# Function tables loaded by hand, and three layer norms joined to the stage ahead of them

**Trace summary.** How to read it: one execution, slowest core, us unless ns; L and a number is a source line. 1 busy time by engine, 2 the same in 40 slices (tenths; PEclk the granted TensorE clock), 3 DMA queues, 4 the chain that set the end, 5 groups by cost and what they waited for, 6 DMA issues and landing times. The chain is left out here.

```text
span 1628.7 us, 22347 instructions
## 1 busy us (share of the span) xinstructions
PE 1176.3 (72%) x8632; PEld 796.5 (49%) x8632; DVE 942.1 (58%) x1539; ACT 633.9 (39%) x1192; POOL 693.9 (43%) x607
## 2 busy tenths in 40 slices
PE   3225869965588688667888896788888658747764
PEld 2114648854465477533555554633333337534554
DVE  1775953322665211247999996459889839336222
ACT  4004123314277344251444445145565550326221
POOL 0016522331244266234566655229777817121162
PEclk8557999987689799878999999579899979959998
DMA  3911011010001355303000000001111118000242
GB/s 109 365 58 46 1 47 36 25 59 18 1 21 35 105 174 163 98 0 130 3 2 2 2 2 2 1 1 78 78 78 78 78 77 346 26 19 14 65 124 90
DMA packets 49581, 107.99 MB, mean 66 GB/s; under 512 B 6147, under 2 KB 35715, under 8 KB 44326
## 3 DMA queue, kind: packets, MB, share of 16 engines
q1 hardware_dynamic: 38838, 74.65, 12.9%
q0 software_dynamic: 10640, 31.93, 5.8%
HBM read 75.92 MB, written 40.32 MB: 71 GB/s over the span
## 5 line engine op out<-in xcount | busy, mean ns | idle before, releaser
L2018 ACT ACTIVATE work<-banks 128x384 f32<-128x384 f32 x256 | 104.9, 496 | 114.2 <-PE banks L1973 114.0
L359 POOL DMA_INDIRECT slots<-work,slot_of x80 | 78.3, 979 | 157.4 <-SPq L389 68.8
L2053 DVE TENSOR_REDUCE work<-banks 128x3 f32<-128x384 f32 x256 | 124.5, 550 | 22.9 <-PE banks L1950 22.0
L1338 PE MATMUL banks<-work 128*128 128x256 f32 x296 | 78.9, 414 | 40.2 <-DMA work<-in_l_rows,work 39.1
L2040 DVE SCALAR_TENSOR_TENSOR work<-work,const 128x512 f32<-128x512 f32 x128 | 96.1, 792 | 7.3 <-ACT work L2018 7.3
L2079 POOL TENSOR_TENSOR work<-big_b,const 128x256 f32<-128x256 f32 x64 | 51.2, 804 | 100.5 <-PE banks L1973 100.5
L1430 POOL DMA_INDIRECT choice_out<-work x74 | 71.7, 969 | 49.5 <-DVE work L1401 30.0
L2564 POOL TENSOR_TENSOR work<-work 128x2048 f32<-128x2048 f32 x16 | 72.7, 4544 | 27.8 <-DVE work L2530 27.8
L1338 PEld LDWEIGHTS banks<-work 128*128 128x128 f32 x296 | 57.6, 205 | 53.1 <-issue 33.0
L1140 DVE TENSOR_TENSOR work<-work,banks 128x384 f32<-128x384 f32 x64 | 31.2, 488 | 86.9 <-PE banks L1075 74.7
L1157 POOL DMA_INDIRECT choice_out<-work x40 | 38.3, 959 | 92.2 <-DVE work L1132 82.4
(11 more groups left out here) (453 smaller groups left out, 3182.0 us busy)
## 6 DMA issues: line engine op xcount, KB each, us to landing
combine<-big_b SPq DMA_DIRECT2D x16, 1024.0 KB, 3.8
big_a<-combine SPq DMA_DIRECT2D x12, 1024.0 KB, 6.9
work<-choice_out SPq DMA_DIRECT2D x20, 256.0 KB, 4.4
work<-slots SPq DMA_DIRECT2D x37, 130.0 KB, 3.4
big_a<-in_expert_w SPq DMA_DIRECT2D x1, 4096.0 KB, 15.0
big_b<-combine SPq DMA_DIRECT2D x4, 1024.0 KB, 6.8
slots<-in_empty SPq DMA_DIRECT2D x1, 2990.0 KB, 27.9
slots<-in_empty SPq DMA_DIRECT2D x1, 2600.0 KB, 11.0
```

What stands on the lines that cost most here:

```text
L359: return pool.indirect_dma_start(core.dram[f"slots{layer}"], bass.IndirectOffsetOnAxis(ap=core.slot_of[:, n:n + 1], axis=0), core.rows_sen ...
L1338: pe.matmul(pair(m)[:, h, :], lhsT=w1[:, m % RING, h, :], rhs=x_t[:, m % 2, :], start=True, stop=True).then_inc(in_ready, 1)
L2018: act.activation(pt[:, w % P_RING, g, :], ps[:, banks_of["turned", n], 0:W3], ACT.Exp).then_inc(exp_ready, 1)
L2053: dve.tensor_reduce(m[:, j, g, :], ps[:, banks_of["score", n], 0:W3].rearrange("p (a k) -> p a k", a=3), AX.X, ALU.max, negate=True).then_ ...
```

**Timings so far.**

| what | value |
|---|---|
| median of 3 runs | 1629.31 us (1627.63 to 1633.74) |
| the profiled execution, its own time | 1630.52 us |
| span of its profile | 1628.7 us |
| busy: PE, DVE, POOL, ACT | 1176.3, 942.1, 693.9, 633.9 us |
| mean granted TensorE clock | 0.862 of full speed |
| L327 Square of a chunk of a norm, mean | 630 ns |
| L330 Ln of a chunk, mean | 597 ns |
| table loads outside the norm, one each | lines 258, 445, 451, 462, 605, 1116, 1381, 2236, 2469, 2667, 2737, 2807, 1228 |
| last step of layer 0 on DVE (line 1149) begins, lasts | 374.35 us, 0.69 us |
| last step of layer 2 on DVE (line 2676) begins, lasts | 1407.94 us, 0.43 us |
| first matmul of the router after the norm (line 775): layer 1, layer 3 | 399.53 us, 1431.43 us |

**Task.**

```
for layer in 0..3:
    xn = _layernorm(x, axis=-1)            # mean 0, variance 1 over 128 features, eps 1e-5
    s  = attn[layer](xn)                   # 0: selective scan, 1: squared attention, 2: differential attention, 3: batch norm + softmax
    g  = silu(ffn[layer](xn))              # 0, 1, 3: routed experts; 2: soft slots
    x  = x + s * g
```

**Modification.** The norms ahead of layers 1, 2 and 3 lose their own block; their steps are placed between the last steps of the stage ahead of them (in the endings of the routed experts, the gathered experts and the soft slots). The norm of layer 0 and the one of the slots stay blocks of their own, with squares and roots now interleaved. The two uses of Sqrt and a reciprocal (lines 2237 and 2737) become Ln and Exp.

```diff
+LOG_AND_EXP, SILU_AND_TANH = 6, 18
+def load_functions(core, act, which):
+    act.add_instruction(mybir.InstLoadActFuncSet(name=core.nc.get_next_instruction_name(), act_func_set_id=which))
+class Norm:
...
+    def square(self, act, c):
+        act.wait_ge(self.centred, c + 1)
+        if c >= 2:
+            act.wait_ge(self.var_ready, c - 1)
+        act.activation(self.sq[:, c % 2], self.cen[:, self.chunks[c]], ACT.Square).then_inc(self.sq_ready, 1)
...
+    def inverse_root(self, act, c):
+        bank = self.core.ps[:, self.var_banks[c % 2], :]
+        act.wait_ge(self.var_ready, c + 1)
+        if c >= 2:
+            act.wait_ge(self.norm_ready, c - 1)
+        act.activation(self.inv[:, c % 2], bank, ACT.Ln, bias=LN_EPS).then_inc(self.log_ready, 1)
+        act.wait_ge(self.log_ready, c + 1)
+        act.activation(self.inv[:, c % 2], self.inv[:, c % 2], ACT.Exp, scale=-0.5).then_inc(self.inv_ready, 1)
...
 def norm(core, name, src, dst, tanh=False):
...
+            load_functions(core, act, LOG_AND_EXP)
+            n.square(act, 0)
+            n.square(act, 1)
+            n.inverse_root(act, 0)
+            n.square(act, 2)
+            n.inverse_root(act, 1)
+            n.square(act, 3)
+            n.inverse_root(act, 2)
+            n.inverse_root(act, 3)
+            if tanh:
+                load_functions(core, act, SILU_AND_TANH)
...
+class Ending:
+    def mean(self, pe, c):
+        pe.wait_ge(self.x_ready, c + 1)
+        self.after.mean(pe, c)
+    def tensor(self, pe, add_choices):
+        for c in range(2):
+            add_choices(pe, c)
...
+        self.mean(pe, 0)
+        add_choices(pe, 2)
+        self.mean(pe, 1)
+        add_choices(pe, 3)
+        self.after.variance(pe, 0)
+        self.mean(pe, 2)
+        self.after.variance(pe, 1)
+        self.mean(pe, 3)
+        self.after.variance(pe, 2)
+        self.after.variance(pe, 3)
+    def scalar(self, act):
...
+        self.gate(act, 0)
+        self.gate(act, 1)
+        self.gate(act, 2)
+        self.after.square(act, 0)
+        self.gate(act, 3)
+        load_functions(self.core, act, LOG_AND_EXP)
+        self.after.square(act, 1)
+        self.after.inverse_root(act, 0)
+        self.after.square(act, 2)
+        self.after.inverse_root(act, 1)
+        self.after.square(act, 3)
+        self.after.inverse_root(act, 2)
+        self.after.inverse_root(act, 3)
...
 def slots_out(core, factor, out_y, weights_loaded, after):
+                if w >= 4 and w % 2 == 0:
+                    mean((w - 4) // 2)
+            n.variance(pe, 0)
+            mean(2)
+            n.variance(pe, 1)
+            mean(3)
+            n.variance(pe, 2)
+            n.variance(pe, 3)
...
-        routed_experts(core)
+        routed_experts(core, "n1")
         core.end_layer()
-        norm(core, "n1", core.x, core.xn)
...
-        gathered_experts(core, 1)
+        gathered_experts(core, 1, "n2")
         core.end_layer()
-        norm(core, "n2", core.x, core.xn)
...
-        norm(core, "n3", core.x, core.xn)
```

More of the change, by code:

```diff
@@ L281, in load_rest @@
         sp.dma_start(d[f"slots{n}"], d["empty"][0:TILES[n] * TILE]).then_inc(L[f"slots{n}"], 16)
-def norm(core, name, src, dst, tanh=False):
[L289 to L294, removed]
+def load_functions(core, act, which):
+    act.add_instruction(mybir.InstLoadActFuncSet(name=core.nc.get_next_instruction_name(), act_func_set_id=which))
@@ new lines, with __init__, centre, variance @@
+class Norm:
+    SCRATCH = TOK + 4 * TW
+    def __init__(self, core, name, src, dst, scratch, mean_banks, var_banks):
+        self.core, self.src, self.dst = core, src, dst
+        self.cen = scratch[:, 0:TOK]
+        self.sq = scratch[:, TOK:TOK + 2 * TW].rearrange("p (a t) -> p a t", a=2)
+        self.inv = scratch[:, TOK + 2 * TW:TOK + 4 * TW].rearrange("p (a t) -> p a t", a=2)
+        self.mean_banks, self.var_banks = mean_banks, var_banks
+        (self.mean_ready, self.centred, self.sq_ready, self.var_ready, self.log_ready, self.inv_ready, self.norm_ready) = (
+            core.sem(f"{name}_{n}") for n in ("mean", "centred", "sq", "var", "log", "inv", "norm"))
+        self.chunks = [slice(c * TW, (c + 1) * TW) for c in range(TURNS)]
+    def mean(self, pe, c):
+        bank = self.core.ps[:, self.mean_banks[c % 2], :]
+        if c >= 2:
+            pe.wait_ge(self.centred, c - 1)
+        pe.matmul(bank, lhsT=self.core.c("mean"), rhs=self.src[:, self.chunks[c]], start=True, stop=True).then_inc(self.mean_ready, 1)
+    def centre(self, dve, c):
+        bank = self.core.ps[:, self.mean_banks[c % 2], :]
+        dve.wait_ge(self.mean_ready, c + 1)
+        dve.tensor_tensor(self.cen[:, self.chunks[c]], self.src[:, self.chunks[c]], bank, ALU.subtract).then_inc(self.centred, 1)
+    def square(self, act, c):
[3 more added lines that the diff above has]
+        act.activation(self.sq[:, c % 2], self.cen[:, self.chunks[c]], ACT.Square).then_inc(self.sq_ready, 1)
+    def variance(self, pe, c):
+        bank = self.core.ps[:, self.var_banks[c % 2], :]
+        pe.wait_ge(self.sq_ready, c + 1)
+        if c >= 2:
+            pe.wait_ge(self.log_ready, c - 1)
+        pe.matmul(bank, lhsT=self.core.c("mean"), rhs=self.sq[:, c % 2], start=True, stop=True).then_inc(self.var_ready, 1)
+    def inverse_root(self, act, c):
+        bank = self.core.ps[:, self.var_banks[c % 2], :]
+        act.wait_ge(self.var_ready, c + 1)
+        if c >= 2:
+            act.wait_ge(self.norm_ready, c - 1)
+        act.activation(self.inv[:, c % 2], bank, ACT.Ln, bias=LN_EPS).then_inc(self.log_ready, 1)
+        act.wait_ge(self.log_ready, c + 1)
+        act.activation(self.inv[:, c % 2], self.inv[:, c % 2], ACT.Exp, scale=-0.5).then_inc(self.inv_ready, 1)
+    def scale(self, dve, c):
+        at = self.chunks[c]
+        dve.wait_ge(self.inv_ready, c + 1)
+        dve.tensor_tensor(self.dst[:, at], self.cen[:, at], self.inv[:, c % 2], ALU.mult).then_inc(self.norm_ready, 1)
@@ L295, in norm @@
+def norm(core, name, src, dst, tanh=False):
+    nc = core.nc
+    n = Norm(core, name, src, dst, core.work[:, 0:Norm.SCRATCH], (0, 1), (2, 3))
+    tanh_ready = core.sem(f"{name}_tanh")
     with nc.Block() as block:
@@ L301, in _ @@
                 pe.wait_ge(core.loaded["const"], 16)
[L302 to L306, removed]
+            n.mean(pe, 0)
+            n.mean(pe, 1)
+            n.mean(pe, 2)
@@ L308, in _ @@
+            n.variance(pe, 0)
+            n.mean(pe, 3)
+            for c in range(1, TURNS):
+                n.variance(pe, c)
         @block.vector
         def _(dve):
[L310 to L316, removed]
@@ L318, in _ @@
             for c in range(TURNS):
-                centre(c)
+                n.centre(dve, c)
             for c in range(TURNS):
-                scale(c)
+                n.scale(dve, c)
         @block.scalar
         def _(act):
-            for c, at in enumerate(chunks):
-                act.wait_ge(centred, c + 1)
-                act.activation(sq[:, c], cen[:, at], ACT.Square).then_inc(sq_ready, 1)
-            for c in range(TURNS):
[L329 to L336, removed]
+            load_functions(core, act, LOG_AND_EXP)
+            n.square(act, 0)
[6 more added lines that the diff above has]
+            n.inverse_root(act, 3)
@@ new lines, in _, with __init__, gate, add @@
+            if tanh:
+                load_functions(core, act, SILU_AND_TANH)
+                for c, at in enumerate(n.chunks):
+                    act.wait_ge(n.norm_ready, c + 1)
+                    act.activation(dst[:, at], dst[:, at], ACT.Tanh).then_inc(tanh_ready, 1)
+class Ending:
+    def __init__(self, core, name, fin, after):
+        self.core, self.fin, self.after = core, fin, after
+        self.sum_ready, self.g_ready, self.sg_ready, self.x_ready = (core.sem(f"{name}_{n}") for n in ("sum", "g", "sg", "x"))
+    def gate(self, act, c):
+        act.wait_ge(self.sum_ready, c + 1)
+        if c >= 2:
+            act.wait_ge(self.x_ready, c - 1)
+        act.activation(self.fin[:, c % 2, :], self.core.ps[:, c, :], ACT.Silu).then_inc(self.g_ready, 1)
+    def add(self, dve, c):
+        at = slice(c * TW, (c + 1) * TW)
+        fin = self.fin[:, c % 2, :]
+        dve.wait_ge(self.g_ready, c + 1)
+        dve.tensor_tensor(fin, fin, self.core.s[:, at], ALU.mult).then_inc(self.sg_ready, 1)
+        dve.wait_ge(self.sg_ready, c + 1)
+        dve.tensor_tensor(self.core.x[:, at], self.core.x[:, at], fin, ALU.add).then_inc(self.x_ready, 1)
+    def mean(self, pe, c):
+        pe.wait_ge(self.x_ready, c + 1)
[3 more added lines that the diff above has]
+            add_choices(pe, c)
+        if self.after is None:
+            add_choices(pe, 2)
+            add_choices(pe, 3)
+            return
+        self.mean(pe, 0)
+        add_choices(pe, 2)
+        self.mean(pe, 1)
+        add_choices(pe, 3)
+        self.after.variance(pe, 0)
[5 more added lines that the diff above has]
+    def scalar(self, act):
```

(104 more changed lines are left out.)

**Predicted.** No single engine was taken to bound the kernel; each norm is one chain over TensorE, VectorE and ScalarE. Savings of 10 + 9 + 11.5 + 11.5 + 12 + 4 = 58 us gave 1571 us, 8 times in 10 between 1560 and 1583.

**Effect.** Run time went down by 3.6%.

The changed kernel takes 1569.18 us (median of 4 runs, 1566.1 to 1572.69) against 1630.14 us for the one before (median of 4): a ratio of 0.9642 with a 95% interval of 0.9615 to 0.9669. A second comparison later, on one chip with one of the experiments, gave 1572.04 against 1626.32 us, 0.9669 (0.9644 to 0.9694). The profiled execution took 1569.54 us, its span is 1567.7 us.

The account below looks back on a forecast made before the run.

Parts of the forecast that it names:

- The mechanism forecast: In the norms, ScalarE's 20 + 20 table loads of 1.28 us, 51.3 us in all, were the largest item on the path.
- Norm of layer 0 and norm of the slots: Both stay blocks and drop eight loads each; the slots pay one load ahead of tanh: about 10 and 9 us saved.
- The joined norms, ahead of layers 1, 2 and 3 (n1, n2, n3): Norms at the ends of the stages before them: fewer loads and a shorter chain, saving 11.5, 11.5 and 12 us.
- n3: After the soft slots: two means of 0.9 us lengthen TensorE's last pairs by 1.8 us; router about 1419, 12 us saved.
- the one for the means: At the end of layer 0, TensorE's means of 1.34 us between sums of choices bring the fourth gate some 4 us later.
- The hand-over to the next layer: After the last multiply of a joined norm, passing to the next layer costs 1 us more than inside a layer.
- Elsewhere: Outside the five norms: other loads that vanish and the two reciprocals, partly hidden, save 4 us.

**Why the prediction was right.**

The forecast was 58 us less, 1571 us; measured were 61 us less, 1569.18 us (and 54 us less, 1572.04, in the second comparison). The mechanism forecast, loads that stand in the path, is the one that the runs show. That the sum came within 3 us is in part luck: one of its terms was 4.3 us too small and another 2.3 us too large.

**Main cause: 40 table loads that stood one after the other on the path.** Before, ScalarE loaded a table of 1.283 us ahead of every Ln and every Exp of the five norms, although one set holds both. With the loads by hand, the two reciprocals gone and nothing joined, the kernel took 1579.69 us against 1628.13, 48.4 us less, of the 61 us. Putting 40 loads back into the changed kernel and changing nothing else brought it to 1625.56 us, level with the one before. The reading that told this in advance was the idle time ahead of the loads, 0.4 us over 20 of them: an engine that starts a load the moment it ends the previous work, in a stretch in which VectorE and TensorE wait for it, pays for it in full.

ScalarE's rows of the kernel before, in the norm ahead of layer 1:

```profile
382.45 0.63 ACT L327 ACTIVATE work<-work 128x512 f32<-128x512 f32 x1 [0.58 <-DVE work L312]
383.10 1.28 ACT L330 ACT_TABLE_LOAD   x1
384.39 0.60 ACT L330 ACTIVATE work<-banks 128x512 f32<-128x512 f32 x1
385.01 1.28 ACT L332 ACT_TABLE_LOAD   x1
386.30 0.63 ACT L332 ACTIVATE work<-work 128x512 f32<-128x512 f32 x1
386.95 1.28 ACT L330 ACT_TABLE_LOAD   x1
388.25 0.60 ACT L330 ACTIVATE work<-banks 128x512 f32<-128x512 f32 x1
```

The Trainium skill, page "ScalarE: Activation LUTs", section "What ACT_TABLE_LOAD costs", has 1283 ns for a load and about 1380 ns of drain with it, about 2.66 us for every switch to a different set. The 1283 ns are those of this trace. The drain is not seen here: before, the square ended at 383.08 and the load began at 383.10, the Ln 1.29 us later. By the figure of this page of the Trainium skill 40 switches would be an estimated 106 us; the measurement, 48.4 us for taking them away and 53.5 us of span for putting them back, decides for the 1.28.

**Norm of layer 0 and norm of the slots.** These stayed blocks and lose eight loads each. Forecast 10 and 9 us, measured 10.3 and 9.4. The load at the head of the block is hidden, the one ahead of tanh is not.

**The joined norms, ahead of layers 1, 2 and 3 (n1, n2, n3).** Forecast 11.5, 11.5 and 12 us, measured 12.3, 15.8 and 11.5. A gate is the silu of a chunk on ScalarE in the last steps of a layer. From the first gate to the next stage n1 went from 31.9 to 18.3 us and n2 from 31.9 to 18.1, 13.6 and 13.8 us less.

The term that was mis-sized is the one for the means, which TensorE now takes between the sums that feed the gates. The forecast delays the fourth gate by some 4 us, which is three means of 1.34 us. But the kernel has only two means ahead of the fourth sum, and the 1.34 us were taken from a stretch at a granted clock of 0.68. Between the sums TensorE ran at full clock, and a mean pushed the next sum back by 0.86 us (358.75 to 359.61). So the fourth gate came 7.85 us after the first, where it was 5.36 us before and 9.5 us were forecast. Of these 2.5 us of delay 1.7 are the two means. The other 0.8 lie between the first two gates, where no mean stands and the granted clock was 0.68. In a second trace of the same kernel these two gates are 1.86 us apart and the fourth comes 7.70 us after the first. The hand-over to the next layer costs 1.0 us more than that inside a layer, as forecast (1.3 us from the last multiply to the router, and 0.3 before).

Ahead of the first gate the two layers went opposite ways. The experts of layer 0 took 1.2 us more up to that gate (127.8 and 129.0 us), those of layer 1 2.1 us less. The latter took 134.1 us before and 127.5 to 132.0 us in the six other traces, joined or not; with one trace of the kernel before, whether that is the change or the scatter stays open.

For n3 the stage up to its last gate grew by 2.3 us, from 63.77 to 66.12, and 1.8 was forecast. The two means in its last pairs cost 1.7 us of that (the gates behind them are 7.76 us apart, the others 6.91). The remaining 0.6 lies ahead of them, and with n3 as a block of its own it is there too.

**Elsewhere.** Forecast 4 us from the other loads that vanish and the two reciprocals, measured 1.7 us over everything outside the five stretches. This was the step that failed: no stage shows such a gain in every trace. The projections of layer 0, with a load less, went from 45.44 to 45.56 us, and the batch norm, without its Sqrt and reciprocal, from 19.64 to 19.60. The output stage of the differential attention, without its Sqrt and reciprocal, took 46.1 us before and 45.1 to 46.3 in the six other traces. The 1.7 us are what is left of stages that differ by up to 2.3 us both ways, most of them with no load to lose. The stage that fills the slots loses a load and took 2.0 us less in the changed kernel, but over the six traces without that load it took 241.8 to 245.8 us, in three of them as much as the 245.7 before. In the projections and the batch norm ScalarE waits for others anyway, and a load goes into that wait.

**What the joining is worth.** With the three norms as blocks and all else as changed the kernel took 1579.17 us, and next to the changed kernel on one chip 1582.82 against 1572.04: joining gives about 10 us, a sixth of the gain. By the places where the norms were joined the traces give 7.7 us in one pair and 10.2 in the other, so the size is not known to better than a few us. The stretches of the joined kernel with the 40 loads back are 7.2 us shorter than those of the kernel before (gate to next stage 31.9 to 28.7 and 31.9 to 29.1 in layers 0 and 1, and 88.1 to 87.0 over the last stage of layer 2), while its time, 1625.56 us, can't be told from the 1628.13 of the kernel before. The loads therefore hold the larger share in whatever order the two steps are taken.

**What to carry to other kernels.**

Look at ScalarE's table loads by line: where Ln and Exp (or any pair) alternate and a load stands ahead of each with no idle time before it, each costs its 1.28 us in full, and one set that holds both takes all but the first away. A load is free only where its engine waits anyway, so put it at the head of a block, ahead of the wait for the first result, and don't count loads there as a gain. Joining a stage to the one ahead of it saves the hand-over, but its table load and its matmuls then stand in the older stage's order: count those before counting the block.

**What the hardware showed that was not expected.**

A table load costs the same whether the set changes or not: the 40 loads that were put back name the set that is already loaded, and each took 1283 ns.

The Trainium skill, page "ScalarE activation tables: per-element evaluation and per-set limits", section "What a function is on this engine", says that an instruction costs the same with the same operands whichever table is read. The traces agree within 10 ns: Exp of a 128x512 chunk took 629 ns before, from a set that had to be loaded anew after Ln, and 629 ns after, from the one that holds both; Ln took 597 and 587 ns.

In some stages that the edit doesn't touch TensorE was granted another clock, in both directions. The values are shares of the full clock: 1.00 is the higher of its two levels, 2.4 GHz, 0.50 the lower, 1.2 GHz, and a value between them is a mean over both. The stretches of the slots' norm (its matmuls, then its roots), of the slot experts and of the shared expert; the columns are the window, its length, busy us of PE, PEld, DVE, ACT and POOL, the granted clock, the DMA share and GB/s. The kernel before:

```profile
1312.40:1322.00 9.60, 8.80 (x16) 3.55 (x16) 2.75 (x4) 5.23 (x7) 0.00 (x0) 0.82 0.00 0
1322.00:1337.00 15.00, 0.00 (x0) 0.00 (x1) 2.77 (x4) 14.54 (x18) 0.00 (x0) 0.65 0.00 0
1337.00:1342.30 5.30, 5.22 (x128) 4.98 (x128) 2.08 (x3) 0.00 (x0) 0.00 (x0) 0.70 0.81 297
1511.80:1534.50 22.70, 21.74 (x96) 13.61 (x96) 8.27 (x12) 6.06 (x9) 0.00 (x0) 1.00 0.00 0
```

The changed kernel:

```profile
1268.70:1278.90 10.20, 9.34 (x16) 3.33 (x16) 4.06 (x7) 7.09 (x11) 0.00 (x0) 0.83 0.00 0
1278.90:1283.90 5.00, 0.00 (x0) 0.00 (x0) 1.37 (x2) 4.70 (x7) 0.00 (x0) 0.90 0.00 0
1283.90:1290.50 6.60, 6.46 (x128) 6.22 (x128) 2.08 (x3) 0.00 (x0) 0.00 (x0) 0.56 0.84 315
1449.80:1474.20 24.40, 23.43 (x96) 14.21 (x96) 8.27 (x12) 6.06 (x9) 0.00 (x0) 0.93 0.00 1
```

After 15 us without a matmul the slot experts had a clock of 0.70 and 5.22 us of matmuls; after 5 us without one they had 0.56 and 6.46 us, and the stage took 7.54 instead of 6.29 us. In the kernel with the 40 loads back TensorE stood idle for 9.4 us ahead of this stage, which had 0.58 and took 7.42 us. The shared expert had 0.93 and not 1.00 and took 24.5 instead of 22.8 us. It took 24.5 with the three norms as blocks too, and 22.8 both with all five norms as blocks in the old order, loads by hand, and with the 40 loads back. The router of layer 0 went the other way: its first 6.9 us had 0.62 and not 0.50. The shorter norm ahead of it does not by itself explain that: with the loads by hand and the old order that norm was about as short, and the router had 0.50 as before. Stages that the edit doesn't touch can so differ by 1 or 2 us either way; over the whole span the clock rose from 0.862 to 0.879. What causes it was not tested.
